# A scan stage whose drive of the first channel half is made on TensorE: turned du times diagonals of B

## The diff under test

The drive du * B[n] of half 0 is made by TensorE in steps 1 to 15. Once, B and C are turned (`b_col`, tokens on partitions) and `du` of half 0 is turned (`duT`, in the buffer of `drive`). For each step ScalarE writes eight 128x128 diagonals, the identity times a column of `b_col`, into the buffer `b_row`, where the rows of B and C were until their store to memory is done. TensorE multiplies each 128-token block of `duT` by its diagonal into banks 0 and 1; VectorE scans half 0 from there, multiplies only half 1 by the row of B (now always in banks 2 and 3), and scans half 1. TensorE's order in a step is: drive, sum of half 1 of two steps back, row, sum of half 0 of one step back. The load of `val1T` into `b_row` now waits for the last drive.

```diff
         weighed = sb("weighed", [P, EH, T], stack=mam)
         b_row = sb("b_row", [P, 2, T], stack=mam)
         c_row = sb("c_row", [P, 2, T], stack=mam)
+        b_col = sb("b_col", [P, NT * 2 * NS], stack=mam)
+        diag_B = b_row
+        duT = drive[:, 0, :]
         bc_s = b_row[0:2 * NS, 0, :]
         blank = sb("blank", [P, 3, DX], stack=mam)
...
+        act_diag, pe_drive = sem("act_diag"), sem("pe_drive")
...
+            sp.wait_ge(pe_drive, NS - 1)
             sp.dma_start(b_row[:].rearrange("p a t -> p (a t)"), val1T).then_inc(ld_abs1, 16)
...
+            act.wait_ge(pe_m, PE_M[("bT",)])
+            act.activation(b_col[:], bank(2, 0, NT * 2 * NS), ACT.Copy).then_inc(act_m, 1)
             for b in range(B):
                 act.wait_ge(pe_m, PE_M[("p1T", b)])
                 act.activation(att1[:, :, b, :], bank(4 + b).rearrange("p (h m) -> p h m", h=2), ACT.Copy).then_inc(act_m, 1)
 
...
-            def scan(n, k, first):
-                for h in range(EH):
-                    if not (first and k == 0):
-                        act.wait_ge(dve_state, n * 2 + (h - 1))
-                    if first and k == 0:
-                        act.wait_ge(dve_m, DVE_M[("delta", h)])
-                    act.activation(decay[:, h, :, 1:], delta[:, h, :, 1:], ACT.Exp, scale=A_neg[:, bass.ds(n + h * NS, 1)])\
-                        .then_inc(act_decay, 1)
-
-            scan(0, 0, True)
-            scan(1, 1, True)
-            with act.Fori(1, NS // 2) as j:
-                scan(j * 2, 0, False)
-                scan(j * 2 + 1, 1, False)
+            def decays(n, h, first):
+                if first:
+                    act.wait_ge(dve_m, DVE_M[("delta", h)])
+                else:
+                    act.wait_ge(dve_state, n * 2 + (h - 1))
+                act.activation(decay[:, h, :, 1:], delta[:, h, :, 1:], ACT.Exp, scale=A_neg[:, bass.ds(n + h * NS, 1)])\
+                    .then_inc(act_decay, 1)
+
+            def diagonals(n, k, first):
+                if not first:
+                    act.wait_ge(pe_drive, n - 2)
+                for t in range(NT):
+                    last = act.activation(diag_B[:, k, t * P:t * P + P], ident_s[:], ACT.Copy, scale=b_col[:, bass.ds(n + t * 2 * NS, 1)])
+                last.then_inc(act_diag, 1)
+
+            decays(0, 0, True)
+            decays(0, 1, True)
+            act.wait_ge(pe_m, PE_M[("duT",)])
+            act.activation(duT, ps[:, 6:8, :].rearrange("p c t -> p (c t)"), ACT.Copy).then_inc(act_m, 1)
+            act.wait_ge(act_m, ACT_M[("b_col",)])
+            act.wait_ge(bc_out, 16)
+            diagonals(1, 1, True)
+            decays(1, 0, False)
+            diagonals(2, 0, True)
+            decays(1, 1, False)
+            with act.Fori(1, NS // 2 - 1) as j:
+                for k in range(2):
+                    decays(j * 2 + k, 0, False)
+                    diagonals(j * 2 + (k + 1), 1 - k, False)
+                    decays(j * 2 + k, 1, False)
+            decays(NS - 2, 0, False)
+            diagonals(NS - 1, 1, False)
+            decays(NS - 2, 1, False)
+            decays(NS - 1, 0, False)
+            decays(NS - 1, 1, False)
 
...
-            def row(n, k):
+            def row(n):
                 for c in range(2):
-                    last = mm(bank(2 * k + c), rows_s[:, bass.ds(n, 1)].to_broadcast([96, P]), bc_parts[:, c * 512:c * 512 + 512])
+                    last = mm(bank(2 + c), rows_s[:, bass.ds(n, 1)].to_broadcast([96, P]), bc_parts[:, c * 512:c * 512 + 512])
                 last.then_inc(pe_b, 1)
 
-            def next_row(n, k):
+            def next_row(n):
+                pe.wait_ge(dve_state, n * 2)
+                row(n)
+
+            def next_drive(n, k):
                 pe.wait_ge(dve_state, n * 2 - 1)
-                row(n, k)
+                pe.wait_ge(act_diag, n)
+                for t in range(NT):
+                    last = mm(bank(t // 4, t % 4 * P, t % 4 * P + P), duT[:, t * P:t * P + P], diag_B[:, k, t * P:t * P + P])
+                last.then_inc(pe_drive, 1)
 
             def sums(n, h):
                 pe.wait_ge(pool_w, n * 2 + (h + 1))
@@ -852,18 +887,31 @@
                     last = mm(bank(4 + 2 * h + c), ident_s[:], weighed[:, h, c * 512:c * 512 + 512], False, False)
                 last.then_inc(pe_y, 1)
 
-            pe.wait_ge(act_m, ACT_M[("relu", 1)])
-            row(0, 0)
+            pe.wait_ge(act_m, ACT_M[("relu", 0)])
+            for t in range(NT):
+                last = pe.transpose(bank(2, t * 2 * NS, (t + 1) * 2 * NS), bc_s[:, t * P:t * P + P], ident_s[0:2 * NS, 0:2 * NS])
+            last.then_inc(pe_m, 1)
+            pe.wait_ge(act_m, ACT_M[("b_col",)])
+            row(0)
             pe.wait_ge(act_m, ACT_M[("p1T", B - 1)])
-            for h, c in HC:
-                mm(bank(4 + 2 * h + c), diag_D[:, h, :], u[:, h, c * 512:c * 512 + 512], True, False)
-            next_row(1, 1)
-            with pe.Fori(0, NS // 2 - 1) as j:
+            for c in range(2):
+                mm(bank(4 + c), diag_D[:, 0, :], u[:, 0, c * 512:c * 512 + 512], True, False)
+            pe.wait_ge(dve_m, DVE_M[("du", 0)])
+            for t in range(NT):
+                last = pe.transpose(bank(6 + t // 4, t % 4 * P, t % 4 * P + P), du[:, 0, t * P:t * P + P], ident_s[:])
+            last.then_inc(pe_m, 1)
+            pe.wait_ge(act_m, ACT_M[("duT",)])
+            for c in range(2):
+                mm(bank(6 + c), diag_D[:, 1, :], u[:, 1, c * 512:c * 512 + 512], True, False)
+            next_drive(1, 1)
+            next_row(1)
+            sums(0, 0)
+            with pe.Fori(1, NS // 2) as j:
                 for k in range(2):
-                    sums(j * 2 + k, 0)
-                    sums(j * 2 + k, 1)
-                    next_row(j * 2 + (k + 2), k)
-            sums(NS - 2, 0)
+                    next_drive(j * 2 + k, k)
+                    sums(j * 2 + (k - 2), 1)
+                    next_row(j * 2 + k)
+                    sums(j * 2 + (k - 1), 0)
             sums(NS - 2, 1)
             for h in range(EH):
                 pe.wait_ge(dve_w, h + 1)
@@ -1272,26 +1320,33 @@
             def pair(k):
                 return ps[:, 2 * k:2 * k + 2, :].rearrange("p c t -> p (c t)")
 
-            def scan(n, k, first):
+            def scan(n, k, h, first):
+                dve.wait_ge(act_decay, n * 2 + (h + 1))
+                if not first:
+                    dve.wait_ge(pool_w, n * 2 + (h - 3))
+                dve.tensor_tensor_scan(state[:, 2 * k + h, :], decay[:, h, :, :].rearrange("p b s -> p (b s)"),
+                                       pair(h), 0.0, ALU.mult, ALU.add).then_inc(dve_state, 1)
+
+            def step(n, k, first):
+                dve.wait_ge(pe_drive, n)
+                scan(n, k, 0, first)
                 dve.wait_ge(pe_b, n + 1)
-                if not (first and k == 0):
-                    dve.wait_ge(dve_state, n * 2)
-                for h in range(EH):
-                    dve.tensor_tensor(pair(1 - k if h == 0 else k), du[:, h, :], pair(k), ALU.mult).then_inc(dve_drive, 1)
-                for h in range(EH):
-                    dve.wait_ge(act_decay, n * 2 + (h + 1))
-                    dve.wait_ge(dve_drive, n * 2 + (h + 1))
-                    if not first:
-                        dve.wait_ge(pool_w, n * 2 + (h - 3))
-                    dve.tensor_tensor_scan(state[:, 2 * k + h, :], decay[:, h, :, :].rearrange("p b s -> p (b s)"),
-                                           pair(1 - k if h == 0 else k), 0.0, ALU.mult, ALU.add).then_inc(dve_state, 1)
+                dve.tensor_tensor(pair(1), du[:, 1, :], pair(1), ALU.mult).then_inc(dve_drive, 1)
+                dve.wait_ge(dve_drive, n + 2)
+                scan(n, k, 1, first)
 
             dve.wait_ge(dve_m, DVE_M[("du", 1)])
-            scan(0, 0, True)
-            scan(1, 1, True)
+            dve.wait_ge(pe_b, 1)
+            for h in range(EH):
+                dve.tensor_tensor(pair(h), du[:, h, :], pair(1), ALU.mult).then_inc(dve_drive, 1)
+            dve.wait_ge(dve_drive, 1)
+            scan(0, 0, 0, True)
+            dve.wait_ge(dve_drive, 2)
+            scan(0, 0, 1, True)
+            step(1, 1, True)
             with dve.Fori(1, NS // 2) as j:
-                scan(j * 2, 0, False)
-                scan(j * 2 + 1, 1, False)
+                step(j * 2, 0, False)
+                step(j * 2 + 1, 1, False)
```

More of the change, by code:

```diff
@@ L68 @@
               ("dt", 0), ("dt", 1), ("bc", 0), ("bc", 1), *[("delta", h, c) for h, c in HC],
-              *[("p1T", b) for b in range(B)], *[("yT", b) for b in range(B)], ("absw",))
+              *[("p1T", b) for b in range(B)], ("bT",), ("duT",), *[("yT", b) for b in range(B)], ("absw",))
 ACT_M = counts(*[("x", h, c) for h, c in HC], *[("qk1", j, c) for j, c in HC],
@@ L72 @@
                ("abs", 0), ("abs", 1), ("exp", 0), ("exp", 1), ("relu", 0), ("relu", 1),
```

(2 more changed lines are left out.)

## What the kernel has to compute

```python
DS, DC, EXP = (16, 4, 2)
x_dbl = jnp.einsum('ke,bel->bkl', x_proj_w, u)
dt_lo = x_dbl[:, :DR]
Bm = x_dbl[:, DR:DR + DS]
Cm = x_dbl[:, DR + DS:]
delta = jax.nn.softplus(jnp.einsum('er,brl->bel', dt_proj_w, dt_lo) + dt_proj_b[None, :, None])
A = -jnp.exp(A_log)

def step(state, xs):
    d_t, B_t, C_t, u_t = xs
    dA = jnp.exp(d_t[..., None] * A)
    state = state * dA + (d_t * u_t)[..., None] * B_t[:, None, :]
    y_t = jnp.einsum('ben,bn->be', state, C_t)
    return (state, y_t)
...
y = y + D[None, :, None] * u
y = y * jax.nn.silu(z)
```

## Baseline

| | before |
|---|---|
| median of 3 runs | 718.43 us (717.15 to 720.18) |
| profiled execution: time, span | 715.08 us, 713.2 us |
| PE, PEld busy | 558.4 us (78%), 372.8 us (52%) |
| DVE busy | 452.7 us (63%) |
| ACT busy | 286.9 us (40%) |
| POOL busy | 277.4 us (39%) |

### One profiled run, no edit

The page is one execution under the profiler, slowest core; times in us unless marked ns, Lnnn a source line. Parts: engine busy times, 40 slices in busy tenths (PEclk is TensorE's granted clock), DMA queues, the critical chain, the costliest instruction groups (busy, mean ns, idle before and its releaser), DMA issues.

```text
span 713.2 us, 8308 instructions
## 1 busy us (share of the span) xinstructions
PE 558.4 (78%) x2617; PEld 372.8 (52%) x2621; DVE 452.7 (63%) x833; ACT 286.9 (40%) x603; POOL 277.4 (39%) x254
## 2 busy tenths in 40 slices
PE   6665676673579999999999999406999999917784
PEld 3132122221568788788878877403666666605342
DVE  4898999999856865775676561411355222258794
ACT  4762333345345423622551455202333333301785
POOL 2145667667245434433443450073144333201120
PEclk9956999998699999999999999657999999958898
DMA  8992222231400001001000029421111111030000
GB/s 303 321 291 91 88 81 66 88 119 59 176 2 1 1 2 59 0 0 59 0 0 0 1 76 423 210 104 52 45 38 45 44 46 46 29 133 0 1 30 30
DMA packets 20460, 56.33 MB, mean 79 GB/s; under 512 B 2792, under 2 KB 12912, under 8 KB 18256
## 3 DMA queue, kind: packets, MB, share of 16 engines
q1 hardware_dynamic: 17840, 48.87, 19.7%
q0 software_dynamic: 2592, 7.11, 3.1%
HBM read 41.21 MB, written 14.76 MB: 78 GB/s over the span
## 4 chain that ended last, share of the span: by engine, by line
PE 36%; issue 22%; DVE 16%; POOL 12%; SPq 6%; DMA 4%; ACT 3%; DVEq 0%; POOLq 0%
PE ps L795 32%; POOL probs L476 5%; DVE state L1286 4%; POOL qT L469 4%; SPq L364 4%; POOL x_rows L505 2%; PE ps L1097 1%; DMA bc_all<-b_row 1%; DVE stats L1190 1%; DVE var L1197 1%; DVE g_h L1672 1%; DVE hid_f L1699 1%; SPq L365 1%; POOL kT L469 1%; PE ps L1058 1%
## 5 line engine op out<-in xcount | busy, mean ns | idle before, releaser
L795 PE MATMUL ps<-weighed,ident_s 128*128 128x512 f32 x128 | 65.7, 640 | 35.2 <-POOL weighed L450 31.9
L450 POOL TENSOR_TENSOR weighed<-state,c_row 128x1024 f32<-128x1024 f32 x30 | 70.0, 2354 | 40.1 <-PE ps L795 27.2
L795 PE MATMUL ps<-w_all,x_blk 128*128 (+1 forms) x184 | 84.3, 601 | 0.7 <-ACT x_blk L726 0.7
L476 POOL TENSOR_TENSOR probs<-probs,row_inv 128x256 f32<-128x256 f32 x64 | 52.5, 841 | 76.3 <-DVE row_inv L1371 76.3
L1286 DVE TENSOR_TENSOR_SCAN state<-decay,ps 128x1024 f32<-128x1024 f32 x32 | 71.3, 2271 | 0.0
L608 ACT ACTIVATE decay<-delta,A_neg 128x1020 f32<-128x1020 f32 x32 | 36.6, 1145 | 75.6 <-DVE state L1286 71.0
L518 POOL DMA_INDIRECT y_rows<-y_blk,goal x23 | 28.2, 1228 | 92.4 <-DVE y_blk L1623 48.9
L658 ACT ACTIVATE probs<-ps,neg_max 128x256 f32<-128x256 f32 (+1 forms) x128 | 52.0, 423 | 26.7 <-DVE neg_max L1366 26.6
L795 PEld LDWEIGHTS ps<-weighed,ident_s 128*128 128x128 f32 x128 | 23.0, 198 | 73.0 <-POOL weighed L450 51.4
L795 PE MATMUL ps<-kT,qT 128*128 128x128 f32 (+1 forms) x256 | 57.9, 350 | 2.2 <-POOL qT L469 2.2
L469 POOL TENSOR_TENSOR qT<-rope_a,rope_b 128x512 f32<-128x512 f32 x32 | 40.8, 1275 | 47.5 <-DVE rope_b L1357 47.5
(11 more groups left out here) (285 smaller groups left out, 1235.3 us busy)
## 6 DMA issues: line engine op xcount, KB each, us to landing
w_all<-in_experts SPq DMA_DIRECT2D x8, 1536.0 KB, 12.1
c_row<-bc_all SPq DMA_DIRECT2D x16, 512.0 KB, 3.6
x_rows<-blank SPq DMA_DIRECT2D x8, 903.0 KB, 10.4
wq_s<-in_wq SPq DMA_DIRECT2D x1, 2048.0 KB, 10.7
l_raw<-in_gate1T SPq DMA_DIRECT2D x2, 1024.0 KB, 12.4
wo_s<-in_wo SPq DMA_DIRECT2D x1, 2048.0 KB, 7.7
w_all<-y_rows SPq DMA_DIRECT2D x4, 512.0 KB, 5.3
x_rows<-blank SPq DMA_DIRECT2D x8, 129.0 KB, 11.5
```

The lines of the kernel that those rows point to most:

```text
L450: pool.tensor_tensor(weighed[:, h, :], state[:, 2 * k + h, :], c_row[:, k, :], ALU.mult)\
L476: last = pool.tensor_tensor(part, part, row_inv[:, p % 2, 2 * q:2 * q + 2].unsqueeze(2).to_broadcast([P, 2, hi - lo]), ALU.mult)
L795: return pe.matmul(dst, lhsT, rhs, start=start, stop=stop, skip_group_check=True)
```

## A guess before measuring

VectorE was taken to bound the scan stage: thirteen steps sooner by 0.86 us each, 11.2 us, and about 1 us at the start take 12 us off 718.4. Forecast 706.5 us, range 701.5 to 711.5.

## Measured

Faster: a run takes 1.6% less time than it did.

| | before | after |
|---|---|---|
| median | 717.79 us (4 runs) | 707.09 us (706.04 to 707.59, 4 runs) |
| ratio | | 0.984, interval 0.9819 to 0.986 |
| profiled execution: time, span | 715.08 us, 713.2 us | 706.62 us, 704.8 us |
| DVE busy | 452.7 us | 433.0 us |
| ACT busy | 286.9 us | 323.1 us |

The kernel became 10.7 us faster. In the profiled executions the last scan ends 13.8 us sooner (163.07 us before, 158.61 + 4.46; 149.28 us after, 146.99 + 2.29), but the span is only 8.4 us shorter: the scan stage gains more than the kernel keeps.

A forecast was written before the change was run, and what follows sets the result against it.

The forecast's parts named there:

- VectorE's step: In the scan stage, 4.49 us of scans, 1.13 us of product and 0.15 us of waiting make 5.8 us a step.
- fear of TensorE: In the scan, TensorE needs hardly less than VectorE and the row waits for a scan, so a step takes 5.9 us.
- TensorE's step: In a scan step, drive 1.75 us, sums 3.4 us and row of B 0.43 us: TensorE needs 5.6 us.
- The other way that the forecast feared: Weight loads do not hide: at 0.19 us a pass, drive 3.0 us, TensorE 6.95 us a step, kernel 721 us; slower 0.06.
- The granted clock: Condition of the forecast: the granted clock of 0.97 in the scan stage must hold too.
- ScalarE's diagonals: In a scan step, eight small copies on ScalarE take about 1.7 us, beside two decays.
- the forecast bound of 4.5 us for ScalarE's work: In a scan step, eight small copies and two decays stay under 4.5 us, an estimate, so ScalarE is not the bound.
- About 1 us was forecast for the start: The start of the scan stage was expected to gain about 1 us, beside thirteen steps' 11.2 us.
- the 12 us forecast: Whole kernel: 11.2 us from thirteen steps and about 1 us at the start, 12 us off 718.4.
- Nothing later to give it back: Behind the scan stage, nothing was expected to give back the gain of 12 us.

## Review

### Why the time came out in the forecast range, and which steps of the forecast missed

The main cause is the one forecast: in the scan VectorE set the pace, and the change took one of its two products out of every step but the first. The step fell from 6.76 to 5.80 us. Three runs isolate it. With one such product added to VectorE in the changed kernel the step went to 6.92 us; with the product simply left out of the kernel before, with none of the new matmuls, diagonals or order, it was 5.63 us; with half of the remaining product left out it fell to 5.66 us and stopped there, because the first scan then waited for TensorE.

**VectorE's step.** The forecast added 4.49 us of scans, one product of 1.13 us and 0.15 us of waiting to 5.8 us, and then put the step at 5.9 us for fear of TensorE. The step is 5.80 us; the wait between the product and the scan behind it is 0.21 us. Thirteen steps gave 12.5 us instead of 11.2 us.

**TensorE's step.** The forecast reckoned 5.6 us: 16 passes at about 0.11 us, 3.4 us of sums and 0.43 us of the row. The run with half a product showed 5.66 us, drive to drive. One term came out by luck: the row was put at 0.43 us by two passes at the pace of the sums, but the sums' passes come every 0.43 us, so that working gives 0.86 us; the row's two bf16 passes took 0.43 us together. The other way that the forecast feared, weight loads of 0.19 us that do not hide behind passes of 128 columns, did not come: 16 passes with 16 loads took 1.95 to 2.00 us. (Its terms for that case, 3.0, 3.4 and 0.43 us, make 6.9 us and not the 6.95 us it named.) The granted clock, which had to hold, was 1.00 in the steady stage.

**ScalarE's diagonals.** This term was mis-sized: forecast 1.7 us for eight copies of 128 columns, measured 2.43 us. The forecast went by four copies of 512 columns from PSUM, 0.51 us each, and put a copy of 128 columns at 0.21 us. From SBUF it took 0.30 us. The Trainium skill ("VectorE: DVE Perf Modes", the section on the TRN2 errata) says that ScalarE pays a fixed cost on each instruction with its source in SBUF and gives 350 cycles for 128 elements, an estimate of 0.29 us at the 1.2 GHz that it lists; the measured 0.30 us agrees. It cost nothing here, since ScalarE still idles about 1.0 us in a step, but the forecast bound of 4.5 us for ScalarE's work was passed (2.43 us and two decays of 1.15 us make 4.7 us).

**The ends of the stage.** About 1 us was forecast for the start. By the first scan of step 2 the changed kernel was 2.65 us ahead (about 68.05 against 70.70 us), although its first drive came late, and at the end it gave 1.4 us back, which was not foreseen. These are two sides of one shift: a step now has its product between its two scans (1.21 + 0.21 us), where the kernel before had both products ahead of both scans. Over all fifteen steps the gain is 15 times 0.96 us, 14.5 us, less 0.7 us at the start, where VectorE waited 3.22 us for the first drive and the kernel before only 2.54 us for a row. Together the scans ended 13.8 us sooner, 1.8 us more than the 12 us forecast. The wait for the first drive hangs on when the store of the rows lands, into whose buffer the diagonals go: in the changed kernel with unused matmuls added, all of them behind the scan, the diagonals began 1.65 us earlier, the first drive took 2.42 us instead of 3.41 us, VectorE waited 0.64 us, and the scans ended another 2.64 us sooner.

**What comes behind the scans.** "Nothing later to give it back" is the step that failed. Of the 13.8 us of the profiled execution 5.4 us were lost again: 1.9 us at the start of the attention, 0.5 and 1.3 us at the start of the experts, 0.7 us between them and the feed-forward, 0.9 us at the end and the rest in hundredths. By the medians the kernel kept 10.7 us. In each of the three largest stretches the same matmuls ran at a lower mean clock, 0.84 against 0.92, 0.58 against 0.71 and 0.54 against 0.72, and the long stretches between them took the same time to a hundredth of a microsecond (from the first output copy of the attention to the last root before the experts 237.17 us in both, from the second to the last block of the experts 121.34 us in both). With unused matmuls in TensorE's pauses the clock stayed at 1.0 from the end of the scans through the first values of the attention, and the changed kernel and the kernel before then took 12.10 us each for a stretch that had taken 14.26 and 13.15 us. So the loss there is not a cost that the change brings: it is when TensorE's clock falls in a pause and how long after the pause it rises. In the other places the loss lies in the same matmuls too: ten at the start of the experts were busy 6.62 us against 5.31 us, sixteen ahead of the feed-forward 6.47 us against 5.81 us, the last sixteen 2.92 us against 2.07 us; some 0.3 us more was a longer wait for rows of the experts (26.50 against 26.17 us). That the changed kernel lost and the kernel before did not is chance, and no price of the change: from the last scan to the end five kernels with the same instructions there (two of them on other data, as work of the scan was left out) took 550.1 to 558.2 us, in no order that follows the change, and the profiled execution of the kernel before, at 715.08 us one of its quick ones, had the shortest. With the spare matmuls a pause of 2.74 us for the probabilities was followed by half clock, in the changed kernel without them the same pause of 2.75 us by full clock. The Trainium skill ("TensorE: Matmul & The Clock Gate", the section on the HAM clock gate) says that the clock stands at one of two levels by recent activity and that the moment of its rise varies from run to run, as the monitor behind it runs freely; the rises at 4.2 us and at 5.9 us after the same first matmul, in the two kernels, agree in that the moment varies.

That the time came so close to the forecast, 707.09 against 706.5 us, is partly luck: two misses of a few microseconds, in opposite directions, met: the scan gained 1.8 us more, and the stages behind it gave back some 3 us (13.8 us of one pair of profiles against 10.7 us of the medians).

**What stays open.** At the start of the experts, ahead of the feed-forward and at the end TensorE was not kept busy in any run, so that the clock makes the loss there is read from the longer time of the same matmuls and is not shown by an experiment. Nor do the runs tell why the store of the rows landed earlier in some kernels than in others.

### What to carry to other kernels

Where one engine is busy 97% of a loop's step, moving one of its instructions to engines with room gains that instruction's time less the new wait behind it, up to the point where the next engine stands: add up that engine's work from rows of the same shape first (here 5.6 us reckoned, 5.66 us measured), since it tells that taking still more from VectorE can gain 0.14 us here and no more. An instruction that moves to directly ahead of its consumer brings its own latency into the chain (0.21 us a step here). And a gain in an early stage shifts all that follows against TensorE's clock, so a few microseconds of it may go or come in stages that nobody touched: compare the same instruction in both profiles, and look at the granted clock of the stretches in which the lead changes.

### What was not expected of the hardware

- Keeping TensorE busy through some pauses moved the fall of its clock to the next one: in both kernels with unused matmuls in the first pauses behind the scan the clock was 1.0 up to a wait of 2.74 us for the probabilities and fell to half behind it (turns every 0.21 us), where all five kernels without them came through the same wait, 2.74 or 2.75 us, at full clock (turns every 0.11 us).
- Sixteen float32 passes of 128 columns, each with its own weight load that the profile shows as 0.19 us busy, ran every 0.11 us: the 16 loads, 3.0 us one after the other, took 1.86 us together, so they must overlap each other as well as the matmuls.
